# Cross attention prepared three chunks ahead, with the fp32 matmuls of a slot side by side and a rewritten last turn

### Which function is being tuned?

```python
def reference(x, ctx, mask, ...):
    x = x + self_attention(_layernorm(x), wq, wk, wv, wo)        # 32 heads of 16, 8 key/value heads, causal
    x = x + cross_attention(_layernorm(x), ctx, mask, Wq, Wk, Wv, Wo, qn, kn)
    x = x + ffn(_layernorm(x), ...)
    return x

def cross_attention(h, c, mask, Wq, Wk, Wv, Wo, qn, kn):         # H = 32 heads of 128, KVH = 8
    q, k, v = heads(h @ Wq.T), heads(c @ Wk.T), heads(c @ Wv.T)
    q = rmsnorm(q) * qn
    k = rmsnorm(repeat(k, 4)) * kn                               # 4 query heads share a key/value head
    probs = softmax(q @ k^T / sqrt(128) + mask)                  # per sequence, 64 by 64
    return heads_joined(probs @ repeat(v, 4)) @ Wo.T

def ffn(h, ...):
    route = sum(top_k(h @ gate_w, 2))
    shared = relu(h @ up_w) ** 2 @ down_w
    routed = ((h @ fc1_w @ expert_w) * route) @ fc2_w
    return layernorm(shared + routed) * gamma + beta
```

### What was edited?

Every slot works one chunk further ahead: chunk k + 3 is projected, chunk k + 2 transposed, chunk k + 1 scored, and probabilities and values of chunk k come right before its output projection. The plain fp32 matmuls stand together at the head of the slot. The queries' first half is transposed into PSUM bank `y[0]` in place of `pt`. Three chunks are projected, two transposed and one scored around the end of self attention. Weight pieces are split in slot 0 of each turn, those of the output projection included, partly by another engine than before; the pieces loaded and their order stay. The last turn with the head of the FFN has a new order on every engine. What each matmul computes is unchanged. The diff, cut to its core:

```diff
+EARLY = {name: n for n, name in enumerate(
+    ["lx5", "lx6", (1, C_KV), (1, C_Q), (1, C_Q + 1), (0, C_KT), (0, C_QT), (2, C_KV), (1, C_KT), (1, C_QT),
+     (2, C_Q), (2, C_Q + 1), "lx7"])}
...
 # TensorE, end of self_attention(half)
                 project_chunk_kv(first, 0)
+                project_chunk_q(first, 0)
+                second_norm(5)
+                second_norm(6)
+                project_chunk_kv(first, 1)
+                project_chunk_q(first, 1)
+                transpose_chunk(first, 0)
                 project_out(at, NT - 1, NT)
-                project_chunk_q(first, 0)
-                for i in range(NT - 3, NT):
-                    second_norm(i)
+                project_chunk_kv(first, 2)
+                scores2(first, 0)
+                transpose_chunk(first, 1)
+                project_chunk_q(first, 2)
+                second_norm(7)
 # TensorE, transpose_chunk
+                pe.wait_ge(y_free.sem, at(y_free, max(2 * k - 5, -1)))
                 for h in range(REP):
-                    ins = nc.tensor.transpose(pt[:, h * P:(h + 1) * P], qraw[:, 2 * (k % 2), h], ident[:])
+                    ins = nc.tensor.transpose(y[0][:, h * P:(h + 1) * P], qraw[:, 2 * (k % 2), h], ident[:])
 # TensorE, slot
-            def slot(place, k, front=True, mid=True, back=True):
-                if front:
-                    project_chunk_kv(place, k + 2)
-                if mid:
-                    scores2(place, k + 1)
-                if front:
-                    project_chunk_q(place, k + 2)
-                if back:
-                    outputs(place, k, 0)
-                if mid:
-                    transpose_probs(place.at, k + 1, (k + 1) % PRING)
-                if back:
-                    outputs(place, k, 1)
-                if mid:
-                    values2(place, k + 1)
-                if front:
-                    transpose_chunk(place, k + 2)
+            def slot(place, k):
+                scores2(place, k + 1)
+                transpose_probs(place.at, k, k % PRING)
+                transpose_chunk(place, k + 2)
+                values2(place, k)
+                project_chunk_kv(place, k + 3)
+                project_chunk_q(place, k + 3)
+                outputs(place, k, 0, k + 3)
+                outputs(place, k, 1, k + 3)
 # TensorE, the last turn up to latent(0)
-                slot(turn, 0)
-                slot(turn, 1)
+                scores2(turn, 1)
+                transpose_probs(turn.at, 0, 0)
+                transpose_chunk(turn, 2)
+                values2(turn, 0)
+                project_chunk_kv(turn, 3)
+                project_chunk_q(turn, 3)
+                outputs(turn, 0, 0, 3)
+                scores2(turn, 2)
+                transpose_probs(turn.at, 1, 1)
+                outputs(turn, 0, 1, 3)
+                values2(turn, 1)
+                transpose_chunk(turn, 3)
+                norm(0)
+                outputs(turn, 1, 0, 4)
+                outputs(turn, 1, 1, 4)
                 scores2(turn, 3)
-                norm(0)
-                outputs(turn, 2, 0)
+                transpose_probs(turn.at, 2, 2)
                 norm(1)
-                outputs(turn, 2, 1)
+                values2(turn, 2)
                 norm(2)
+                latent(0)
+                outputs(turn, 2, 0, 4)
                 norm(3)
-                latent(0)
+                outputs(turn, 2, 1, 4)
                 transpose_probs(turn.at, 3, 3)
...
 # ScalarE, slot
+                evacuate_probs(at, k, k % 2)
+                transposed_chunk(place, k + 2)
+                outputs_hi(at, k)
+                exps(at, k + 1, (k + 1) % PRING)
+                if k == 0:
+                    out_weights(place, 4)
+                    out_weights(place, 5)
+                keys_and_values(place, k + 3)
+                if next_group and k == 0:
                     split_piece(place, 6)
                     split_piece(place, 7)
+                queries(place, k + 3, 0)
+                queries(place, k + 3, 1)
+                if next_group and k == 0:
                     split_piece(place, 8)
                     split_piece(place, 9)
...
 # VectorE, slot
+                add_and_max(at, k + 1, (k + 1) % PRING)
+                outputs_lo(at, k)
+                sums(at, k + 1, (k + 1) % PRING)
+                if k == 0:
+                    weights_lo(place, 4)
+                    weights_lo(place, 5)
+                key_squares(place, k + 3)
+                query_squares(place, k + 3, 0)
+                query_squares(place, k + 3, 1)
+                variance(at, k + 3)
+                update_x(at, 2 * k)
+                scale_chunk(at, k + 3)
+                update_x(at, 2 * k + 1)
+                if k == 0:
+                    weights_lo(place, 8)
+                    weights_lo(place, 9)
 # GpSimd, slot
+                subtract_max(at, k + 1, (k + 1) % PRING)
+                normalise_probs(at, k + 1, (k + 1) % PRING)
+                if next_group and k == 0:
+                    pool.wait_ge(w_lo_done, place.piece(6)[1])
                     split_piece(place, 6)
                     split_piece(place, 7)
+                norm_rsqrt(at, k + 3)
```

More of the change, by code:

```diff
@@ L252, in lx @@
                 return Place(1, half).at, A1[half][f"lx{i}"]
-            return Place(2, half, 0).at, i - (NT - 3)
+            return Place(2, half, 0).at, EARLY[f"lx{i}"]
         def piece_target(stage_no, n, part):
@@ L674, in values2, with outputs @@
                 ins.then_inc(ot_rdy.sem, 1)
[L676 removed]
+            def outputs(place, k, t, queries):
                 if t == 0 and k % CHUNKS == 0:
                     pieces_split(place, 5)
+                if t == 0:
+                    pe.wait_ge(qt_done.sem, place.at(qt_done, queries))
                 project_out(place.at, 2 * k + t, k + 1)
[L681 to L697 removed]
+            def slot(place, k):
[7 more added lines that the diff above has]
+                outputs(place, k, 1, k + 3)
             def cross_attention(half):
[L700 to L702 removed]
                 with pe.Fori(0, NG - 1) as turn:
@@ L782, in last_turn_and_ffn @@
                 transpose_latent(0)
-                outputs(turn, 3, 0)
-                outputs(turn, 3, 1)
+                outputs(turn, 3, 0, 4)
+                outputs(turn, 3, 1, 4)
                 norm(4)
@@ L1003, in self_attention, with transposed_chunk @@
                 queries(first, 0, 1)
[L1004 to L1008, removed]
+                second_norm_hi(5)
+                second_norm_hi(6)
+                keys_and_values(first, 1)
+                queries(first, 1, 0)
+                queries(first, 1, 1)
+                transposed_chunk(first, 0)
+                keys_and_values(first, 2)
+                transposed_chunk(first, 1)
+                exps(first.at, 0, 0)
+                queries(first, 2, 0)
+                queries(first, 2, 1)
+                second_norm_hi(7)
+            def transposed_chunk(place, k):
+                at, n = use(place, k, C_KT)
                 c = k % CHUNKS
@@ L1026, in out_weights, with slot @@
             def out_weights(place, n):
-                act.wait_ge(y_rdy.sem, place.at(y_rdy, NT * (n // 6)))
+                act.wait_ge(y_rdy.sem, place.at(y_rdy, 0))
                 split_piece(place, n)
-            def slot(place, k, front=True, mid=True, next_group=True):
+            def slot(place, k, next_group=True):
                 at = place.at
[L1032 to L1035, removed]
+                evacuate_probs(at, k, k % 2)
[7 more added lines that the diff above has]
+                if next_group and k == 0:
                     split_piece(place, 6)
                     split_piece(place, 7)
[L1038 to L1044, removed]
+                queries(place, k + 3, 0)
+                queries(place, k + 3, 1)
+                if next_group and k == 0:
                     split_piece(place, 8)
-                if mid:
-                    evacuate_probs(at, k + 1, (k + 1) % 2)
-                if next_group and k == 1:
                     split_piece(place, 9)
[L1050 to L1056, removed]
-            def cross_attention(half):
[L1059 to L1063, removed]
+            def cross_attention(half):
                 with act.Fori(0, NG - 1) as turn:
@@ L1093, in last_turn_and_ffn @@
                 slot(turn, 0, next_group=False)
-                keys_and_values(turn, 3)
+                split_piece(place, 0)
+                split_piece(place, 1)
+                evacuate_probs(turn.at, 1, 1)
+                split_piece(place, 2)
+                outputs_hi(turn.at, 1)
+                transposed_chunk(turn, 3)
                 exps(turn.at, 2, 2)
[L1096 to L1099, removed]
+                norm_hi(0)
+                split_piece(place, 3)
                 evacuate_probs(turn.at, 2, 0)
```

(133 more changed lines are left out.)

16 lines of the change are left out of this document (7 added, 9 removed).

### What did one profiled run look like?

One profiled execution on the slowest core, in us unless ns is written; L12 is line 12 of the kernel. 1 busy time (PEld: TensorE's weight loads), 2 busy tenths in 40 slices (PEclk: granted clock), 3 DMA queues, 4 the chain that ended last, 5 costly groups with the idle time before them and its releaser, 6 DMA issues.

```text
span 1763.0 us, 29565 instructions
## 1 busy us (share of the span) xinstructions
PE 1686.5 (96%) x11352; PEld 1385.4 (79%) x11352; DVE 945.2 (54%) x1657; ACT 744.7 (42%) x1332; POOL 656.5 (37%) x511
## 2 busy tenths in 40 slices
PE   6899899999999999989978989999999999999898
PEld 5566788888888888878965567888888888887797
DVE  4488354554544545574545873554545545447643
ACT  2575344444444444431226743444444444444221
POOL 3496323233243332470125852333232332435500
PEclk9999899999999999999999998999999999999999
DMA  4110011010110101121121100110110201111000
GB/s 162 60 43 1 19 43 38 21 59 18 42 42 24 54 18 48 48 72 36 49 68 52 31 1 19 43 59 18 42 40 19 59 18 42 42 38 57 21 19 24
DMA packets 25871, 70.92 MB, mean 40 GB/s; under 512 B 3152, under 2 KB 3152, under 8 KB 25808
## 3 DMA queue, kind: packets, MB, share of 16 engines
q1 hardware_dynamic: 25808, 70.05, 12.8%
HBM read 65.85 MB, written 4.19 MB: 40 GB/s over the span
## 4 chain that ended last, share of the span: by engine, by line
PE 85%; DVE 8%; POOL 3%; ACT 2%; issue 2%; DMA 1%; POOLq 0%; SPq 0%; DVEq 0%; ACTq 0%
PE acc L394 14%; PE acc L396 13%; PE acc L395 13%; PE y L394 9%; PE y L396 8%; PE y L395 8%; PE sc L657 4%; PE ot L671 4%; PE pt L435 2%; PE acc L412 2%; PE sc L574 2%; PE pt L641 2%; PE acc L637 1%; DVE xn_lo L1163 1%; DVE w_lo L1163 1%
## 5 line engine op out<-in xcount | busy, mean ns | idle before, releaser
L1604 POOL TENSOR_TENSOR prob<-prob,pmax 128x512 f32<-128x512 f32 x128 | 133.4, 1043 | 363.9 <-DVE pmax L1205 363.5
L1591 POOL TENSOR_TENSOR w_lo<-stage,w_hi 128x1024 fp32r<-128x1024 f32 (+1 forms) x88 | 171.5, 1958 | 258.7 <-ACT w_hi L825 258.7
L394 PE MATMUL acc<-w_hi,xn_hi 128*128 128x512 f32 (+1 forms) x576 | 228.4, 397 | 11.2 <-DVE xn_lo L1163 11.2
L394 PE MATMUL y<-w_hi 128*128 128x512 f32 x576 | 236.7, 411 | 0.9 <-issue 0.9
L396 PE MATMUL y<-w_hi,w_lo 128*128 128x512 f32 x576 | 225.6, 392 | 0.0
L395 PE MATMUL y<-w_lo,w_hi 128*128 128x512 f32 x576 | 224.6, 390 | 0.0
L396 PE MATMUL acc<-w_hi,xn_lo 128*128 128x512 f32 (+1 forms) x576 | 220.9, 384 | 0.0
L395 PE MATMUL acc<-w_lo,xn_hi 128*128 128x512 f32 (+1 forms) x576 | 220.6, 383 | 0.0
L1163 DVE TENSOR_TENSOR w_lo<-ot,w_hi 128x1024 fp32r<-128x1024 f32 (+1 forms) x80 | 89.4, 1118 | 190.2 <-ACT w_hi L1024 189.9
L1610 POOL TENSOR_TENSOR prob<-prob,prec 128x512 f32<-128x512 f32 x128 | 147.8, 1155 | 89.4 <-DVE prec L1213 89.4
L1595 POOL TENSOR_TENSOR qkrs<-qkve,mhalf 128x10 f32<-128x10 f32 x64 | 125.0, 1953 | 149.5 <-DVE qkve L1297 149.5
(11 more groups left out here) (132 smaller groups left out, 3658.2 us busy)
## 6 DMA issues: line engine op xcount, KB each, us to landing
stage<-in_w_cross SPq DMA_DIRECT2D x64, 512.0 KB, 3.6
stage<-in_w_cross SPq DMA_DIRECT2D x32, 256.0 KB, 2.9
stage<-in_w_ffn SPq DMA_DIRECT2D x16, 512.0 KB, 3.5
x<-in_x SPq DMA_DIRECT2D x8, 512.0 KB, 3.9
stage<-in_w_self SPq DMA_DIRECT2D x8, 512.0 KB, 4.4
kt<-in_ctx SPq DMA_DIRECT2D x16, 256.0 KB, 2.7
out_x<-x SPq DMA_DIRECT2D x16, 256.0 KB, 2.0
stage<-in_w_self SPq DMA_DIRECT2D x4, 256.0 KB, 3.3
```

What stands on the lines that cost most here:

```text
L394: nc.tensor.matmul(target, l_hi, r_hi, start=first, stop=False)
L1591: nc.gpsimd.tensor_tensor(low, stage[:, place.slot(n), 0:width], high.bitcast(F32), ALU.subtract).then_inc(w_lo_done, 1)
L1604: nc.gpsimd.tensor_tensor(pr, pr, spread(pmax[:, buffer, :], 8, SEQ), ALU.subtract).then_inc(s_sub.sem, 1)
```

### How long did it take before?

| what | value |
|---|---|
| time, median of 3 | 1762.97 us (1762.72 to 1764.52) |
| profiled execution: time, span | 1764.76 us, 1763.0 us |
| TensorE busy | 1686.5 us, 96% of the span |
| VectorE, ScalarE, GpSimd busy | 945.2, 744.7, 656.5 us |
| TensorE's granted clock, mean | 0.987 of full speed |
| TensorE busy from 265 to 680 us (cross attention, first half) | 415.00 of 415.00 us |
| the same from 1085 to 1530 us (second half) | 445.00 of 445.00 us |
| one slot, scores to next scores (300.55 to 318.40 us) | 17.85 us |
| share of the last-ending chain on TensorE | 85% |

### Faster or slower?

The edit hardly moved the run time (-0.28%).

The kernel after took 1758.93 us (median, 1754.87 to 1763.88) against 1763.62 us for the kernel before (1762.09 to 1766.25), a ratio of 0.9972 with a 95% interval of 0.9965 to 0.9979: 4.7 us, or 0.28%, less. It is faster, but by less than a third of the 15 us that were forecast, and its runs spread over 9 us where those of before spread over 4. The profiled execution took 1760.09 us, with a span of 1758.4 us against 1763.0 us.

What follows compares the result with a forecast made beforehand. The prediction took TensorE to bound the kernel where the change acts. Its terms, 17 (slots) + 1 (last turns) - 6 (slot 0) + 3 (seams), made 15 us less: 1748 us, range 1737 to 1759 us.

Steps and rivals of the forecast that it cites:

- TensorE's issue rate is what counts in the loops: Cross attention loops: TensorE is busy without a gap, 17.85 us a slot, so matmul spacing and new waits alone count.
- the norm chain still fits: Ordinary loop slots: scaled queries need 6.0 us, the new order leaves about 6.9 us, so TensorE doesn't wait.
- the step that three fp32 stretches become one: Loop slots: two exits and one or two entries go, 0.3 us a slot, about 17 us less over 56 slots.
- the step that ScalarE evacuates the queries late in slot 0 of each turn: Slot 0 of each turn: ScalarE stands before a late weight piece; 0.4 us in 14 slots, 6 us back.
- the seams: Seams: most of the 9.4 us wait for scaled queries goes, chunk 2 waits some 4 us each half; net 2 to 3 us gained.
- the step that the last turns count nothing either way: Last turns: earlier waits are only a few microseconds, so nothing is counted for waits either way.
- 1 us of fewer borders: Last turns: fewer borders between fp32 and fp32r matmuls, 1 us less.

### Why was the prediction right in its direction and wrong in its size?

The forecast was 15 us less, 1748 us; measured were 4.7 us less, 1758.93 us, at the very top of the stated range of 1737 to 1759 us. That it lies in the range at all is luck: the largest errors have opposite signs and partly cancelled.

**Main cause of the measured gain.** At the two seams from self to cross attention, TensorE projects the next chunks while the norm of a chunk's queries runs on the other engines. The traces put 8.7 us of gain there. With the transposes of chunk 0 alone moved back close behind chunk 0's queries, TensorE waited 3.92 us for them in each half (2.5 us more idle time, as two short waits went) and the kernel took 1763.59 us, 1.0002 times the kernel before: without that hiding, nothing is gained. The 4.7 us are what is left of this gain and of 3.6 us in the slots after the last turns lost 8.7 us.

**Right: TensorE's issue rate is what counts in the loops, and the norm chain still fits.** The prediction allowed the norm of a chunk's queries (evacuation, squares, power, scaling) 6.0 us, and saw 6.9 us in an ordinary slot between the end of their projection and their transposes. All loop slots but the first of each half take 17.79 us without a wait, and the scaled queries are ready 1.2 us ahead of use.

**Wrong: the step that three fp32 stretches become one, so that two exits and one or two entries go, 0.3 us a slot and 17 us in all.** The slot with one fp32 stretch takes 17.79 us where it took 17.855: 0.067 us, 3.7 us over 56 slots. This step alone missed by 13 us and is the main cause of the error. The prediction read the 0.10 us lost after the scores as the price of going from fp32 to fp32r. But full fp32 matmuls behind the scores lose as much (0.14 us over four transposes): the step from matmuls that use half the array (the scores, with 64 columns of weights, and the values, with 64 rows) to full ones costs it, with or without a change of type. The old slot had four changes between the two, around the scores and around the values, and the merged slot has four as well.

Distances of the starts give the account. The borders with fp32r cost 0.50 us a slot before (behind the scores 0.11, the probabilities 0.13 and the queries' transposes 0.08, ahead of the scores and of the values 0.09 each) and 0.18 us after (ahead of the scores and behind the values, 0.09 each), so 0.32 us went, as forecast. But inside the fp32 stretches there was one change between half and full before (values to transposes, 0.06 us), and there are two after (scores to transposes 0.14 us, transposes to values 0.17 us). These took 0.25 us back, and the prediction had put them at nothing.

Three runs show it. With the probabilities' transposes put between the halves of the scores, all fp32, the slot rose to 18.09 us and the kernel to 1775.06 us, so a change of shape costs 0.15 us there. With the scores right ahead of the values, two changes fewer in the same single stretch, the slot fell to 17.60 us and the kernel took 1742.94 us. With the probabilities taken out of the stretch the slot was 17.86 us, as in the kernel before with its three stretches.

The Trainium skill, TensorEngine Tiling (Array Packing), Key Properties, says: "Changing tiling mode (not just tile) drains the TensorE". The traces agree for each step between full and half matmuls (0.49 or 0.53 us for four transposes next to one, 0.35 us elsewhere); at the step from 64 columns to 64 rows no loss could be seen, and there the measurement decides.

**Wrong: the step that ScalarE evacuates the queries late in slot 0 of each turn, at 0.4 us in 14 such slots, 6 us back.** ScalarE did wait for a weight piece there (2.4 us at 292.21 us in the trace) and evacuated a little late. But the scaled queries were ready at 299.35 us and the transposes of that chunk began at 300.44 us: they were 1.1 us early where they are 1.2 us early in an ordinary slot, and slot 0 takes 17.79 us too. The delay was 0.1 us and not 0.4, and the prediction, which had found a margin of 0.9 us, forgot to set it against the delay.

**Half right: the seams.** That chunk 2 would wait some 4 us in each half came true (3.8 us, twice). The net gain was put at 2 to 3 us and was 8.7. Only the waits for scaled queries were counted, not the wait for the probabilities (1.22 us in each half) and the lower clock behind all these short waits: in the first half the clock was granted at 0.80 from 186 to 196 us and 0.81 from 196 to 208 us before, and at 1.00 from 185 to 205 us after. In the traces TensorE stood idle for 17.2 us in the two stretches before and for 13.0 us after. So the waits make 4.2 of the 8.7 us, and most of the rest is the clock, whose mean over the stretches rose from 0.91 and 0.93 to 0.95 and 0.98. The part of the clock varies: in two other kernels with the same seam, changed only in the last turn, the stretch took 71.70 to 72.63 us, and here 73.02 and 71.74.

**Wrong: the step that the last turns count nothing either way, but for 1 us of fewer borders.** They lost 8.7 us, as much as the seams gained. TensorE was idle longer there, 7.96 and 8.15 us in the two stretches against 6.52 and 6.53 before, which is 3.1 us. Most of the other 5.6 us is the clock, 0.91 and 0.95 of full speed on average against 0.98.

In the new order GpSimd splits a weight piece just as VectorE starts to scale the keys of the last chunk, and the scaling took 2.62 us and not 0.43. Behind it TensorE waited 2.27 us for the first norm of the FFN, and then ran at a lower clock: output matmuls started 0.43 us apart and not 0.23. With the two pieces behind the norm on GpSimd, the scaling took 0.42 us, this wait 0.34 us, the clock stayed up, the two stretches took 3.6 us less and the kernel 1756.01 us. But the idle time didn't shrink (8.73 us in each half), as later waits for VectorE grew; the 3.6 us are clock. In a trace of the kernel with the scores done in two halves, whose last turn is the same, the same 2.27 us wait was followed in the second half by the full clock, and the stretch took 74.67 us with the collision against 74.9 without. So the collision makes the wait, and what it costs on average is not settled by these runs. What is left of the loss without it is 5.1 us, and 4.4 of them are the longer idle time: TensorE waits for VectorE's norms and low parts in the new order. With the norm's transposes merely moved one output tile later, the wait moved to the attention output's low part and the kernel took 1762.54 us.

The Trainium skill, SBUF — State Buffer, "SBUF: two separate sides", says that the port pair that VectorE and GpSimd share is an exclusive lock held for the whole instruction, also against a VectorE operation with two inputs in SBUF when GpSimd reads SBUF. The spans of the scaling agree: both its inputs lie in SBUF, it started 0.06 us after GpSimd's 2.40 us and ended 0.28 us after them.

The errors partly cancelled: a forecast gain 13 us too high in the slots and 10 us too high in the last turns stands against one 6 us too low in slot 0, 6 us too low at the seams and 1 us too low elsewhere.

### What carries over to other kernels?

On TensorE, count the steps between full and partly filled arrays in a steady slot before you count the steps between data types, and put the partly filled matmuls next to one another: here that order was worth 0.185 us in each slot, nearly three times what one fp32 stretch in place of three was worth. At a seam, put other chunks' projections between a product and the transposes that wait for its norm. And when the order of a saturated tail is rewritten, look at each large GpSimd operation for the VectorE operation that it holds up, and judge the result by TensorE's idle time over the whole tail and by the granted clock: here one wait fell by 1.9 us, and others took its place.

### What did the hardware show that was not expected?

- A step from scores (128x64 weights) to values (64x128 weights) cost nothing (1.08 us for the scores, as ahead of full matmuls), while the steps between either of them and full matmuls cost 0.06 to 0.17 us in the distances of the starts.
- A step from fp32r matmuls into full fp32 transposes costs nothing (0.23 us from the last output matmul to the transposes). The way back costs 0.09 us at the second matmul, and some 0.04 us more over the ten behind it.
- GpSimd did not hold up every VectorE operation. The scaling of the keys, both inputs in SBUF, took 2.62 us beside GpSimd's splitting of a piece. In the same trace the low part of the attention output (731.96 us), which reads one input from PSUM, took its usual 1.21 us, though GpSimd had started to split a piece at 731.72 us for 2.55 us.
- The clock's answer to one and the same wait varies. Behind the 2.27 us wait of the last turn the output matmuls started 0.43 us apart, the lower of the two levels (1.2 GHz where 0.23 us is 2.4 GHz), for some 5 us in the first half and for 2 us in the second. In a kernel with the same last turn, whose scores were done in two halves in the loops, they started 0.23 us apart behind that wait in the second half. A view of the first half's stretch by engine (us, busy us with instructions of PE, PEld, DVE, ACT and POOL, then PEclk, DMA share, GB/s), first of the kernel after, then of the one with the pieces behind the norm:

```profile
733.00:739.00 6.00, 5.78 (x15) 4.40 (x15) 3.01 (x10) 1.53 (x2) 5.38 (x4) 0.52 0.29 90
```

```profile
729.00:735.00 6.00, 6.00 (x36) 4.75 (x38) 4.44 (x14) 1.78 (x3) 5.72 (x5) 1.00 0.28 90
```

In the first, TensorE was busy nearly throughout and did 15 matmuls in 6 us; in the second 36. A busy share of 96% hides this, and the granted clock shows it. It may be why the kernel after spreads over 9 us; that was not tried.
